# Layer 0 of a two-layer graph network: the store of gathered target rows is issued by ACT behind its copy of their transposes, instead of by SP

## The chip, the cores and the metric

The kernel runs on one core of a Trainium2 chip. The metric is the device time of one execution in microseconds (us). Before the change it is 1650.44 us, the median of three runs (1649.79 to 1656.58). Engines are named PE (TensorE), DVE (VectorE), ACT (ScalarE), POOL (GpSimd) and SP (SyncE, which here only issues DMAs).

## The reference

There are 50000 nodes with rows of 128 floats, and 25000 edges with a source and a target node, sorted by target. Layer 0 is graph attention with 8 heads: the edge's target row gives a query, its source row a key and a value; scores get a softmax over the edges of one target; the weighted values are summed per target. Then residual and layer norm for all rows. Layer 1 is a relational layer with 8 bases, again residual and layer norm.

```
k = (x @ Wk.T + bk); q = (x @ Wq.T + bq); v = (x @ Wv.T + bv)
att = ((q[dst] + edge_weight * rel_att) * k[src]).sum(-1) / sqrt(dk)
e = exp(att - segment_max(att)[dst]); w = e / segment_sum(e, dst)[dst]
h = segment_sum(w * (v[src] @ rel_msg), dst)
x = layernorm(x + relu(h))            # layer 0, then layer 1 in the same frame
```

## The kernel before, in words

Edges are laid out as 128 partitions by T = 196 columns and processed in NG = 49 turns of G = 4 columns. For each turn POOL gathers, one indirect DMA a column, four columns of source rows and then four of target rows from x (line 686) into `ends` (`gathered_f` in the trace), which has two slots, so that turn i reuses the slot of turn i - 2. Before the source half it waits for PE's transposes of turn i - 2 (`t_full`), before the target half for those and for `saved`, the landing of the store of turn i - 2's target rows. That store keeps the target rows of every edge in a DRAM table, `xd_kept[0]`; the residual of layer 0 reads them back much later (`z_f<-xd_kept`, line 727).

PE (line 795) transposes both halves when they have landed. ACT (`copy_ends`, line 896) copies the transposes of the source (e = 0) and then of the target (e = 1) out of PSUM. PE projects them to keys, values and queries (lines 805 to 818), DVE makes the scores (lines 1023 to 1037).

Beside this runs the dense work: all nodes' rows pass in 49 chunks of 512 KB through three buffers `xin`. SP loads a chunk (`load_x`, line 721) when the store of the chunk three before it has landed (`x_out`), DVE takes its statistics (`x_measure`, lines 263 to 275), ACT normalises it (line 908) and issues its store to `x1_table` itself (line 913; `x_table` in the trace). `DENSE_AT` lays two chunks on even turns and one on odd ones until turn 24, then thins out to the end at about turn 41. From turn 20 on SP also writes zeros over `delta_table`, one 512 KB chunk a turn (`clear`, line 743). From turn 24 on every second turn has one of the sum steps (`STEP_AT`), which run on behind turn 48 at their own pace; for them SP reads target rows back (line 727) and saves sums (731) and normalised rows (735).

The order on each engine is written out by hand and is the program order. SP's iteration i is: wait for the target rows of turn i (`dst_in`), issue their store (line 751), then `load_x` of the turn's chunks, then the clear, then the steps' transfers; in the last turn it waits for all stores first. ACT's iteration i is: `copy_ends(i + 1)`, deviations of the chunks, copies of V (918), normalising. After its 392 gathers POOL scatters the 197 columns of layer 0's result into `x1_table` (line 695), four for each finished step (`normed`); layer 1 gathers from that table.

Of the kernel before, what the change touches and what calls it, by code (L numbers as in the profile page):

```python
# [21 lines left out]
G = 4  # L22
NG = T // G
# [542 lines left out]
def within(k):  # L566

    return k if 0 <= k < NG else None


def ends_before(i, e):

    return i + sum(TURNED_AT[g + 2 * (1 - e)] <= i - 2 for g in range(NG))
# [12 lines left out]
def flow0(nc, m):  # L586
# [6 lines left out]
    with ExitStack() as c:  # L593
        new_sem = m["first_sems"]

        def sb(name, shape, dt=F32):
            return c.enter_context(nc.sbuf_tensor(f"{name}_f", shape, dt))
# [4 lines left out]
        def sems(name, n=2):  # L602
            return [sem(f"{name}{k}_") for k in range(n)]

        ends = sb("gathered", [P, 2, 2, G, D])
# [41 lines left out]
        src_in, dst_in, saved = (sems(n) for n in ("src_in", "dst_in", "saved"))  # L647
# [17 lines left out]
        def x_part(d):  # L665
            return LASTP if d == NG - 1 else P

        def x_chunk(table, d):
            return table[d * CHUNK:d * CHUNK + x_part(d) * CH, :].rearrange("(p j) d -> p j d", j=CH)

        def turn_of(g):
            return rows[:, 1 + G * g:1 + G * g + G, :]
# [43 lines left out]
        @block.sync  # L716
        def _(sp):
            def load_x(d):
                if d >= XS:
                    sp.wait_ge(x_out[d % XS], 16 * (d // XS))  # L720
                sp.dma_start(xin[0:x_part(d), d % XS, :, :], x_chunk(m["x"], d)).then_inc(x_in[d % XS], 16)

            def load_end(g):
                if g >= 4:
                    sp.wait_ge(normed, g - 3)
                sp.wait_ge(saved[g % 2], 16 * (g // 2 + 1))
                sp.dma_start(z[:, g % 4, :, :], m["xd_kept"][0][:, G * g:G * g + G, :]).then_inc(xd_in[g % 4], 16)

            def keep(g):
                sp.wait_ge(summed, G * (g + 1))  # L730
                sp.dma_start(m["sums_table"][:, 1 + G * g:1 + G * g + G, :], turn_of(g)).then_inc(kept[g % 4], 16)

            def save(g):
                sp.wait_ge(normed, g + 1)
                sp.dma_start(m["xd_kept"][1][:, G * g:G * g + G, :], turn_of(g)).then_inc(s_saved, 16)

            for d in range(XS):
                load_x(d)
            sp.wait_ge(m["s_pool_done"], 1)
            sp.dma_start(m["sums_table"][:, 0, :], rows[:, 0, :]).then_inc(kept_first, 16)  # L740
            def clear(d):
                np = x_part(d)
                sp.dma_start(x_chunk(m["delta_table"], d), rows[0:np, 0:1, :].to_broadcast([np, CH, D]))\
                    .then_inc(s_cleared, 16)

            for i in range(LAST_TURN + 4):
                k, done, long_done = STEP_AT.get(i - 2), STEP_AT.get(i - 3), STEP_AT.get(i - 4)
                if i < NG:
                    s, u = i % 2, i // 2
                    sp.wait_ge(dst_in[s], 64 * (u + 1))  # L750
                    sp.dma_start(m["xd_kept"][0][:, G * i:G * i + G, :], ends[:, s, 1, :, :]).then_inc(saved[s], 16)
                    if i == NG - 1:
                        for s in range(2):
                            sp.wait_ge(saved[s], 16 * len(range(s, NG, 2)))
                for d in DENSE_AT.get(i, ()):
                    if d >= XS:
                        load_x(d)
                if 0 <= i - CLEAR_FROM < NG:
                    clear(i - CLEAR_FROM)
                if STEP_AT.get(i) == 0:  # L760
                    load_end(0)
                if k is not None and within(k + 1) is not None:
                    load_end(k + 1)
                if done is not None and within(done) is not None:
                    keep(done)
                if long_done is not None and within(long_done - 2) is not None:
                    save(long_done - 2)
            sp.wait_ge(normed, NG - 3)
            sp.dma_start(z[:, NG % 4, 0, :], m["xd_kept"][0][:, 0, :]).then_inc(xd_in[NG % 4], 16)
            sp.wait_ge(normed, NG + 1)  # L770
            sp.dma_start(m["xd_kept"][1][:, T, :], rows[:, FIX, :]).then_inc(s_saved, 16)
            sp.wait_ge(s_saved, 16 * (NG + 1))
            sp.wait_ge(s_cleared, 16 * NG)
# [112 lines left out]
        def _(act):  # L886
            def copy_ends(i):
                s, u = i % 2, i // 2
                for e in range(2):
                    act.wait_ge(t_full[e], ends_before(i, e) + 1)  # L890
                    if i >= 2 and e == 0:
                        last = 2 * (i - 2) + 1
                        act.wait_ge(kv_done[last % KV], last // KV + 1)
                    elif i >= 2:
                        act.wait_ge(q_done, i - 1)
                    nc.scalar.activation(ends_t[:, s, e, :], ps_t[e][:, :], ACT.Copy).then_inc(t_free[e], 1)  # L896

            def x_deviation(d):
                act.wait_ge(x_stats, d + 1)
                nc.scalar.activation(x_sd[0:x_part(d), d % XM, :], x_mv[0:x_part(d), d % XM, 1, :], ACT.Sqrt,  # L900
                                     bias=m["eps_col"][0:x_part(d), :], scale=1.0 / D).then_inc(x_sd_ready, 1)
# [43 lines left out]
            def copy_hot(g):  # L945
# [3 lines left out]
                nc.scalar.activation(hot_t[:, g % 2, :], ps_t[1][:, 0:P], ACT.Copy).then_inc(t_free[1], 1)  # L949

            copy_ends(0)
            for i in range(LAST_TURN + 1):
                k, spread = TURNED.get(i), DENSE_AT.get(i - 1, ())
                turned = k is not None and within(k - 2) is not None
                if i + 1 < NG:
                    copy_ends(i + 1)
# [1256 lines left out]
```

## Time and profile before

| | |
|---|---|
| median of three runs | 1650.44 us (1649.79 to 1656.58) |
| the profiled execution | 1655.61 us, its span 1653.9 |
| DVE, PE, POOL, ACT busy | 82%, 80%, 69%, 56% of the span |
| POOL's gathers of layer 0 | first at 6.7 us, last at 530.4 |
| POOL's scatters of layer 0 | first at 531.6 us, last at 799.1 |

The profile is one execution of the program. A group or an instruction has its busy time, and the idle time of its engine just ahead of it is put down to what came last (its releaser). "issue" is a gap that nothing in the profile explains. A letter q behind an engine (SPq, ACTq) marks what its sequencer does, such as issuing a DMA. PEclk is the share of TensorE's full clock that was granted.

### The profile page before, as it was taken

What the parts mean: (1) busy time and instruction counts of PE and PEld (TensorE: products, weight loads), DVE (VectorE), ACT (ScalarE), POOL (GpSimd) and SP (SyncE); (2) the same over time, 40 slices, a digit from 0 to 9 for tenths busy, and PEclk for the clock granted to TensorE, in tenths of its full rate; (3) what the DMA queues carried; (4) which work ended last, traced back from release to release, by engine and by line L of the source; (5) the groups of instructions that cost most, each with busy time, mean ns of one, the idle gap of its engine ahead of it and who ended that gap; (6) DMA issues with size and microseconds to landing.
All of it is one profiled execution on the core that took longest, in us unless ns stands there. A gap on an engine that the chain in (4) does not pass through costs nothing.

```text
span 1653.9 us, 26969 instructions
## 1 busy us (share of the span) xinstructions
PE 1322.3 (80%) x7117; PEld 1009.6 (61%) x7117; DVE 1358.5 (82%) x5739; ACT 933.8 (56%) x2450; POOL 1139.2 (69%) x1199
## 2 busy tenths in 40 slices
PE   4777877868888487286499999999999848988893
PEld 3555555545666375275377777777777637777672
DVE  6676867686866897796389999999999967999995
ACT  1666666664544365264135555556557624888885
POOL 6776766767777777777755777777777749566630
PEclk9888887789988655555799999999999958999997
DMA  4666668887765498265234444444444456888862
GB/s 135 201 217 217 196 211 248 263 266 225 224 204 171 146 330 278 89 205 171 81 96 129 143 144 144 144 144 141 138 150 136 149 181 247 304 296 292 288 227 90
DMA packets 234441, 316.92 MB, mean 192 GB/s; under 512 B 27002, under 2 KB 156870, under 8 KB 234288
## 3 DMA queue, kind: packets, MB, share of 16 engines
q1 hardware_dynamic: 188312, 207.29, 39.9%
q0 software_dynamic: 31488, 56.69, 11.6%
q10 hardware_dynamic: 14488, 51.22, 7.8%
q8 instruction: 58, 0.95, 0.2%
q14 instruction: 95, 0.78, 0.1%
HBM read 168.82 MB, written 154.13 MB: 195 GB/s over the span
## 4 chain that ended last, share of the span: by engine, by line
DVE 32%; PE 30%; DMA 9%; POOL 9%; issue 9%; ACT 8%; SPq 1%; ACTq 1%; DVEq 0%; POOLq 0%
PE ps_p_g L1464 13%; POOL gathered_f L686 7%; PE ps_x_g L1468 5%; DMA gathered_f<-in_x,gather_idx 3%; ACT xin_f L908 3%; DVE even_g L1725 3%; DMA xd_kept<-gathered_f 3%; PE ps_u_o L2032 3%; DVE odd_g L1725 3%; PE ps_qkv_f L809 2%; DVE rows L1196 2%; DMA x_table<-xin_f 2%; ACT rows L2064 2%; DVE rows L2149 2%; DVE st_f L263 2%
## 5 line engine op out<-in xcount | busy, mean ns | idle before, releaser
L686 POOL DMA_INDIRECT gathered_f<-in_x,gather_idx x392 | 373.1, 952 | 155.1 <-issue 110.9
L1464 PE MATMUL ps_p_g<-bases_sb_g,gathered_t_g 128*128 128x384 f32 (+1 forms) x1176 | 376.5, 455 | 2.7 <-DVE odd_g L1725 0.9
L1464 PEld LDWEIGHTS ps_p_g<-bases_sb_g,gathered_t_g 128*128 128x128 f32 x1176 | 206.6, 190 | 113.1 <-DVE odd_g L1725 13.3
L1357 POOL DMA_INDIRECT delta_table<-rows,scatter_idx x197 | 207.4, 1053 | 63.2 <-issue 56.6
L1384 POOL DMA_INDIRECT gathered_g<-x_table,gather_idx x196 | 191.7, 978 | 83.5 <-issue 57.3
L695 POOL DMA_INDIRECT x_table<-rows,scatter_idx x197 | 201.7, 1024 | 65.7 <-issue 62.5
L1725 DVE SCALAR_TENSOR_TENSOR even_g<-ps_p_g,coef,even_g 128x128 f32<-128x128 f32 x588 | 205.5, 349 | 50.5 <-ACT odd_g L1550 49.7
L2177 POOL TENSOR_TENSOR rows<-rows,a_all_o 128x256 f32<-128x256 f32 x196 | 160.9, 854 | 110.1 <-DMA rows<-delta_table 91.7
L1725 DVE SCALAR_TENSOR_TENSOR odd_g<-ps_p_g,coef,odd_g 128x128 f32<-128x128 f32 x588 | 203.8, 347 | 0.0
L1549 ACT ACTIVATE even_g<-ps_p_g,coef 128x128 f32<-128x128 f32 x196 | 71.9, 367 | 167.9 <-PE ps_p_g L1464 139.3
L2064 ACT ACTIVATE rows<-rows,shift_o,rstd_o 128x128 f32<-128x128 f32 x392 | 160.3, 483 | 2.0 <-ACT rows L2064 1.4
L908 ACT ACTIVATE xin_f<-xin_f,x_shift_f,x_rstd_f 128x128 f32<-128x128 f32 (+1 forms) x392 | 156.6, 482 | 5.7 <-ACT xin_f L908 5.7
L795 PE MATMUL ps_t_f<-ident,gathered_f 128*128 128x128 f32 x392 | 67.6, 300 | 113.2 <-DMA gathered_f<-in_x,gather_idx 98.2
L1468 PEld LDWEIGHTS ps_x_g<-xg_g 128*128 128x128 f32 (+1 forms) x784 | 119.5, 194 | 36.4 <-issue 23.9
L1468 PE MATMUL ps_x_g<-xg_g 128*128 128x129 f32 (+1 forms) x784 | 120.5, 277 | 23.9 <-DMA xg_g<-x_table 23.9
L809 PE MATMUL ps_qkv_f<-wkv_sb,gathered_t_f 128*128 128x256 f32 x392 | 137.1, 482 | 0.0
L1023 DVE SCALAR_TENSOR_TENSOR q_sb_f<-rel_att_all,ew_sb,ps_qkv_f 128x128 f32<-128x128 f32 x196 | 54.9, 343 | 88.1 <-PE ps_qkv_f L818 87.9
L795 PEld LDWEIGHTS ps_t_f<-ident,gathered_f 128*128 128x128 f32 x392 | 47.3, 152 | 127.2 <-DMA gathered_f<-in_x,gather_idx 112.8
L896 ACT ACTIVATE gathered_t_f<-ps_t_f 128x512 f32<-128x512 f32 x98 | 56.0, 596 | 113.7 <-PE ps_t_f L795 98.7
L2032 PE MATMUL ps_u_o<-w_scaled_o,x_t_o 128*128 128x128 f32 x784 | 115.7, 292 | 0.0
L2032 PEld LDWEIGHTS ps_u_o<-w_scaled_o,x_t_o 128*128 128x128 f32 x784 | 96.9, 194 | 22.6 <-issue 22.6
L784 PE MATMUL ps_qkv_f<-ident 128*128 128x128 f32 x768 | 105.8, 284 | 0.0
(363 smaller groups left out, 2918.2 us busy)
## 6 DMA issues: line engine op xcount, KB each, us to landing
sums_table<-rows SPq DMA_DIRECT2D x98, 256.0 KB, 4.6
xin_f<-in_x SPq DMA_DIRECT2D x48, 512.0 KB, 4.2
x_table<-xin_f ACTq DMA_DIRECT2D x48, 512.0 KB, 4.5
delta_table<-rows SPq DMA_DIRECT2D x48, 512.0 KB
xg_g<-x_table SPq DMA_DIRECT2D x48, 512.0 KB, 4.5
rows<-x_table SPq DMA_DIRECT2D x48, 512.0 KB, 5.5
rows<-delta_table SPq DMA_DIRECT2D x48, 512.0 KB, 6.7
out<-rows ACTq DMA_DIRECT2D x48, 512.0 KB, 6.0
```

The costliest lines, as they stand in the source:

```text
L686: nc.gpsimd.indirect_dma_start(out=ends[:, s, e, j, :], out_offset=None, in_=m["x"][:, :], in_offset=bass.IndirectOffsetOnAxis(ap=gather_i ...
L695: nc.gpsimd.indirect_dma_start(out=m["x1_table"][:, :], out_offset=bass.IndirectOffsetOnAxis(ap=scatter_idx[:, col:col + 1], axis=0), in_= ...
L809: last = mm(ps_kv[b][:, j, :], ends_t[:, s, 0, a:a + P], m["wkv_sb"][:, :], start=False, stop=True, skip_group_check=True)
L908: last = nc.scalar.activation(xin[0:np, s, j, :], xin[0:np, s, j, :], ACT.Identity, bias=x_shift[0:np, d % XM, j:j + 1], scale=x_rstd[0:np ...
L1357: nc.gpsimd.indirect_dma_start(out=m["delta_table"][:, :], out_offset=bass.IndirectOffsetOnAxis(ap=scatter_idx[:, col:col + 1], axis=0), i ...
L1384: nc.gpsimd.indirect_dma_start(out=ends[:, i % 4, j, :], out_offset=None, in_=m["x1_table"][:, :], in_offset=bass.IndirectOffsetOnAxis(ap= ...
L1464: mm(ps_p[:, j % 2, k, 0:b - a], ends_t[:, i % 2, j * P:(j + 1) * P], bases_sb[:, a:b], start=True, stop=True).then_inc(based[k][j % 2], 1)
L1468: return mm(out, lhs_t, rhs, start=False, stop=False, skip_group_check=True)
L1725: return stt(out, product(j, b), coef[:, t, b:b + 1], out, ALU.mult, ALU.add)
L2032: last = mm(ps_u[:, s, j, :], x1_t[:, s, j * P:(j + 1) * P], w_scaled[:, :], start=False, stop=True, skip_group_check=True)
L2064: last = nc.scalar.activation(y[:, s4, j, :], z[:, s4, j, :], ACT.Identity, bias=shift[:, s4, j:j + 1], scale=rstd[:, s4, j:j + 1])
L2177: last = nc.gpsimd.tensor_tensor(delta[:, s8, j:j + 2, :], delta[:, s8, j:j + 2, :], a_all[:, :].unsqueeze(1).to_broadcast([P, 2, D]), ALU ...
```

## The change

The wait of SP for the target rows and its store are taken out of SP's loop; the wait for all stores in the last turn stays. ACT issues the store of the same rows with the same semaphore, directly behind its copy of their transposes. ACT needs no wait of its own for the rows: the transposes that it copied were made from them.

```diff
             for i in range(LAST_TURN + 4):
                 k, done, long_done = STEP_AT.get(i - 2), STEP_AT.get(i - 3), STEP_AT.get(i - 4)
-                if i < NG:
-                    s, u = i % 2, i // 2
-                    sp.wait_ge(dst_in[s], 64 * (u + 1))
-                    sp.dma_start(m["xd_kept"][0][:, G * i:G * i + G, :], ends[:, s, 1, :, :]).then_inc(saved[s], 16)
-                    if i == NG - 1:
-                        for s in range(2):
-                            sp.wait_ge(saved[s], 16 * len(range(s, NG, 2)))
+                if i == NG - 1:
+                    for s in range(2):
+                        sp.wait_ge(saved[s], 16 * len(range(s, NG, 2)))
                 for d in DENSE_AT.get(i, ()):
...
                     nc.scalar.activation(ends_t[:, s, e, :], ps_t[e][:, :], ACT.Copy).then_inc(t_free[e], 1)
+                    if e == 1:
+                        act.dma_start(m["xd_kept"][0][:, G * i:G * i + G, :], ends[:, s, 1, :, :])\
+                            .then_inc(saved[s], 16)
```

## Rows read from the trace of the kernel before

**Rows 1.** The gathering line 686: durations, then its engine's idle time by releaser

```profile
L686 POOL DMA_INDIRECT gathered_f<-in_x,gather_idx x392: 938/944/1475, 6.7 to 530.4; - x196
  issue: 110.9, 364
  DMA xd_kept<-gathered_f: 37.4, 19
...
  PE ps_t_f L795: 3.2, 8
```

**Rows 2.** POOL's timeline: start, duration, instruction, [idle before it, releaser]

```profile
220.52 0.94 POOL L686 DMA_INDIRECT gathered_f<-in_x,gather_idx  x1 [8.34 <-DMA xd_kept<-gathered_f]
...
344.55 0.94 POOL L686 DMA_INDIRECT gathered_f<-in_x,gather_idx  x1 [7.57 <-DMA xd_kept<-gathered_f]
```

**Rows 3.** SP's own waits from 0 to 560 us: total, times, longest

```profile
SPq L721 <- DMA x_table<-xin_f: 260.7, 39, 12.7
SPq L751 <- DMA gathered_f<-in_x,gather_idx: 159.0, 22, 12.5
```

**Rows 4.** SP's timeline around the stores of turns 17 and 28

```profile
208.44 5.40 SPq L721 DMA_DIRECT2D xin_f<-in_x  x2
213.89 0.43 SPq L751 DMA_DIRECT2D xd_kept<-gathered_f  x1
...
337.02 1.59 SPq L751 DMA_DIRECT2D xd_kept<-gathered_f  x1
```

**Rows 5.** ACT's timeline, copies of turns 17, 18, 28 and 29

```profile
208.90 1.09 ACT L896 ACTIVATE gathered_t_f<-ps_t_f 128x512 f32<-128x512 f32 x2 [0.49 <-ACT xin_f L908]
...
214.31 1.08 ACT L896 ACTIVATE gathered_t_f<-ps_t_f 128x512 f32<-128x512 f32 x2 [0.48 <-ACT xin_f L908]
...
330.94 1.09 ACT L896 ACTIVATE gathered_t_f<-ps_t_f 128x512 f32<-128x512 f32 x2 [0.46 <-ACT xin_f L908]
...
336.68 1.09 ACT L896 ACTIVATE gathered_t_f<-ps_t_f 128x512 f32<-128x512 f32 x2 [0.49 <-ACT xin_f L908]
```

**Rows 6.** The chain of waits from 200 to 222 us: shares, and one piece

```profile
by line: ACT xin_f L908 42.7%; DMA x_table<-xin_f 25.6%; DMA xd_kept<-gathered_f 19.8%; ACT rows L918 5.0%; issue 3.7%; ACTq L913 3.1%; ACT gathered_t_f L896 2.9%; ACT x_sd_f L900 2.2%; SPq L721 1.5%; DVE x_st_f L263 0.9%; DVE x_mv_f L272 0
...
213.86 5.62 DMA x_table<-xin_f
```

**Rows 7.** The scattering line 695: durations, and its engine's idle time by releaser

```profile
L695 POOL DMA_INDIRECT x_table<-rows,scatter_idx x197: 982/982/1568, 531.6 to 799.1; - x197
...
  ACT rows L935: 3.2, 1
```

**Rows 8.** SP's store, line 751: duration in ns and landing, each min/median/max

```profile
L751 SPq DMA_DIRECT2D xd_kept<-gathered_f x49: 319/431/1639, 22.5 to 533.5; - x49
...
DMA to landing us min/median/max: 2.0/4.4/8.0
```

**Rows 9.** ACT's issue of the x chunks' stores, line 913

```profile
L913 ACTq DMA_DIRECT2D x_table<-xin_f x49: 325/326/481, 48.2 to 496.1; - x49
```

**Rows 10.** ACT's longest wait from 57 to 350 us: total, times, longest

```profile
ACT x_sd_f L900 <- DVE x_mv_f L275: 49.6, 24, 7.2
```

**Rows 11.** Stretches: length, busy PE, PEld, DVE, ACT, POOL, clock, DMA share, GB/s

```profile
57.00:350.00 293.00, 219.77 (x1122) 154.90 (x1122) 213.56 (x986) 188.02 (x468) 197.16 (x209) 0.84 0.73 232
350.00:450.00 100.00, 80.91 (x485) 59.68 (x485) 73.14 (x305) 48.95 (x122) 75.92 (x80) 0.94 0.71 227
```

**Rows 12.** DVE's wait for loaded x chunks from 0 to 560 us

```profile
DVE x_st_f L263 <- DMA xin_f<-in_x: 6.0, 3, 2.2
```

**Rows 13.** The last turn on SP, ACT and DVE

```profile
533.51 0.32 SPq L751 DMA_DIRECT2D xd_kept<-gathered_f  x1
...
537.04 0.60 ACT L896 ACTIVATE gathered_t_f<-ps_t_f 128x512 f32<-128x512 f32 x1 [0.71 <-PE ps_t_f L795]
...
563.12 0.66 DVE L1139 SCALAR_TENSOR_TENSOR z_f<-rows,z_f 128x512 f32<-128x512 f32 x1
```

**Rows 14.** The page's DMA issues: KB each, median us to landing

```profile
xin_f<-in_x SPq DMA_DIRECT2D x48, 512.0 KB, 4.2
```

## The prediction

> **What bounds the kernel now.** No engine is busy for more than 82% of the span, so the averages decide nothing. The view of the gathering line on POOL does. Layer 0 gathers 392 times, from 6.7 to 530.4 us, and POOL stood idle ahead of them for 110.9 us of ordinary gaps (0.30 us each), for 37.4 us in 19 waits until a store of target rows had landed (xd_kept<-gathered_f), and for 3.2 us on PE [rows 1]. A gather of 0.944 us and a gap of 0.30 make 9.97 us for the eight of a turn. With every gap taken off, the 19 waits hold 37.4 - 19 x 0.30 = 31.7 us of true stall, and PE 3.2 - 8 x 0.30 = 0.8. Seven waits hold it: POOL's timeline has 2.25, 2.52, 4.49, 2.15, 8.34, 6.39 and 7.57 us, ahead of the target gathers of turns 5, 9, 13, 17, 19, 23 and 30 (each waits for the store two turns before); two of them are shown [rows 2].
>
> Why is a store late? SP's own waits up to 560 us are 260.7 us in 39 waits at load_x for a normalised chunk to land, and 159.0 us in 22 waits at the store for the gather [rows 3]. SP works in order, and load_x stands between two stores. Turn 17 shows it whole: SP issued its two load_x from 208.44 on, over 5.40 us, and the store at 213.89 right behind the second [rows 4]; ACT had copied both transposes of that turn at 208.90 to 209.99 [rows 5], so the rows had lain in SBUF for longer still. The chain of waits between 200 and 222 us is ACT normalising (43%), the landing of x chunks (26%) and of stores (20%): the x traffic reaches POOL through SP's order [rows 6].
>
> **After the gathers nothing is bought or lost.** POOL goes straight into 197 scatters, 531.6 to 799.1 us, and waits there for ACT once, 3.2 us [rows 7]; layer 1 starts when the last has landed. The sum steps that feed the scatters start behind turn 48. Both shift with the end of the gathers, so a microsecond taken there is one of the kernel.
>
> **The change part by part.**
>
> 1. SP loses 49 waits for the gather and 49 issues of a median 0.431 us [rows 8]. SP's issue time is worth nothing; what counts is that the store no longer stands behind load_x.
>
> 2. ACT gains 49 issues. Its x_table issue takes 0.326 us [rows 9], with what lies around it 0.40 of ACT's order; 49 x 0.40 = 19.6 us. Lower bound of the cost 0: between 57 and 350 us ACT waits 24 times, 49.6 us, for the x statistics of DVE alone [rows 10]. Upper bound 19.6, every issue on the path. That stretch holds 209 gathers, 26.1 turns, and 188.0 us of ACT [rows 11]: 7.2 us a turn, 0.5 for x_table issues, 0.4 new, 8.1 of POOL's 10. I take 1 us, nearest to the row of waits, which is far larger than what is added in the stretch (10 us). Queued behind the issue are the x deviation and the copies of V, which DVE's scores wait for; where the cover is gone they are 0.4 us later in that turn.
>
> 3. The store now goes out behind the second copy of its turn. I put the end of that copy, as it stands in the seven stalls, plus 0.05 us and a landing, against the moment at which POOL would have been there unstalled (start, less the wait, plus 0.30). For the landing I take 6.3 us: in the stalls of stores 17 and 28 POOL restarts 6.6 and 7.5 us behind the issue [rows 2, 4], 0.7 of it POOL's own restart, so 5.9 and 6.8; the median of all 49 is 4.4 [rows 8], but the late ones follow a 512 KB transfer closely, and will on ACT's queue too. For stores 3, 7, 11, 15, 17, 21, 28: 59.7 against 62.1; 101.9 against 104.3; 146.1 against 146.5; 189.2 against 190.7; 216.3 against 212.5; 259.1 against 260.5; 338.4 against 337.3. Five are in time; two are 3.8 and 1.1 us late, with 0.4 each for the restart 5.7 us returned. Bounds: landing 2.0, nothing returned; landing 8.0, the longest of the 49, about 10.
>
> 4. The stalls were also breathing space in which PE, DVE and ACT caught up. From 57 to 350 us PE was busy 219.8 and DVE 213.6 us, 8.4 and 8.2 a turn, and from 350 to 450 us POOL ran 80 gathers in 100 us unhindered [rows 11]; but the 1.5 x chunks a turn belong to the first stretch only. There ACT's double turn (two copies, two chunks of 3.2, their issues) comes to some 10.4 us and a single one to 5.4, with two new issues 16.6 of 20. Late copies recover: behind those of turn 17 the next pair follows after 5.4 us, behind turn 28's after 5.7 [rows 5]. I take 3 us returned, between 0 and 19 (the last is a pace of 10.7 for 27 turns).
>
> 5. Loads and clears of SP no longer wait for the gather. Loads are already issued when a buffer is free, so 0; bounds a gain of 6 (DVE's three waits for a load, 6.0 us [rows 12]) and a loss of 4 (clears that come earlier beside the gathers, where DMA is 73% busy; one more microsecond for each of the four clears in the stretch before turn 24).
>
> 6. The last turn: ACT's second copy starts at 537.04, SP's store went at 533.51 [rows 13], so SP, which waits for all stores there, resumes 4.1 us later relative to the gathers. Behind it stand a clear and a z load that DVE uses at 563.12. Cost 0; 4.1 without that cover.
>
> Sum: 31.7 + 0.8 removed, 5.7 + 3 + 1 returned, 22.8, say 23 us. The profiled execution took 1655.6 us (its span 1653.9 and 1.7 around it) and becomes 1632.6. It lies 5.2 above the median of the three runs, inside their spread, so the same 23 come off the median: 1650.4 - 23 = 1627.4 us.
>
> **A rule that speaks against it.** The row has POOL waiting 37.4 us for stores, of which no part is SP's issue time: 49 issues of 0.431 are 21 us in the whole phase [rows 1, 8]. The Trainium skill, "DMA: Bandwidth & Descriptors", section "Issuing engines are not separate DMA queues", says that transfers issued from SP, ACT or POOL end on the same 16 engines and interleave, so spreading them saves only issue time; by that rule the sum would be nothing, 1650 us. The trace agrees on bandwidth, but the stall here is a foreign wait ahead of the store in SP's order.
>
> **Rivals.**
>
> A. The wait is exchanged (no change). The x chunks' round trip, not SP's order, sets the pace, and POOL waits for ACT's late copies instead. For it: the chain's 43% of ACT and 26% of chunk landings [rows 6]; a buffer of xin returns every two turns, and the trip (load 4.2 [rows 14], some 4.7 for the statistics of two chunks, 7 for normalising them, landing 5.6 in the chain) is near two turns' 20 us. Against it: in the stalls of stores 17 and 28 ACT's copies ended 3.9 and 5.0 us ahead of SP's issue [rows 4, 5]. Gain 0 to 8: 1642 to 1650.
>
> B. Slower. ACT is the pace of turns 3 to 30, and its new issue lies on it ahead of V and the x chunks: A's zero, and 27 x 0.40 = 10.8 us lost, 1661. It decides from where copy end plus landing passes POOL's return (three groups of four gathers, 15.3 us, so a copy that ends 9 us behind the turn's last gather) in most turns. In the seven worst it does so in two.
>
> C. Full gain, 32 us: 1618. For it: the quick recovery of ACT [rows 5] and landings near 4.4. Against it: the two late stores of step 3.
>
> D. Half gain, 12 us: 1638. The 13 double turns return about 1.5 us each, because each meets POOL without a pause behind the last.
>
> **How the numbers follow.** Forecast (17 to 29 us) 0.45, C 0.17, D 0.20, A 0.13, B 0.05. No change is what a measurement of this kernel can't tell apart, within 0.5%, 1642.2 to 1658.7. Forecast, C and D are faster, 0.82; A is no change with some edge of D, 0.14; B is slower, 0.04. The range, 1614 to 1643, reaches from the full gain plus a little of the granted clock (0.84 in the first stretch, 0.94 in the next [rows 11]) to where A begins.
>
> **What would show it.** Right: POOL's waits for xd_kept fall from 37.4 us to 15 or less with the gaps in them; gathers end near 508 instead of 531 us and scatters near 777 instead of 800; a turn takes 10.2 us; SP still waits for x_table, but nobody for SP. Step 3 is wrong if the store lands above 7 us on ACT's queue or the long waits stay; step 2 if ACT's waits for statistics vanish; step 4 if waits of POOL for PE or stores grow in turns where there were none. As a whole it is wrong if the gathers end after 520 us, or early with the scatters still ending near 800.

## The result: 0.9921 of before, a little over half of the gain that was forecast

The changed kernel takes 1638.98 us, the median of 11 runs (1635.71 to 1646.3), beside 1655.64 of the kernel before on the same chips. The ratio, which uses all runs, is 0.9921, 95% interval 0.9903 to 0.9938: 13 us, between 10 and 16. (The means of the same runs lie 13.3 us apart, the two medians 16.7.) The forecast was 23 us and the time it gives is 1627.4. The number is that of rival D (12 us, 1638), but not its mechanism: D took some 1.5 us from each of 13 double turns, and what came is two large stalls and a few small ones. The profiled execution took 1642.46 us, its span 1640.8, 13.1 less than before.

First the gathering line again, with the change: durations, then the idle time of its engine by releaser.

```profile
L686 POOL DMA_INDIRECT gathered_f<-in_x,gather_idx x392: 938/944/1442, 7.0 to 518.5; - x196
  issue: 113.1, 371
  DMA xd_kept<-gathered_f: 23.1, 15
...
  PE ps_t_f L791: 2.0, 5
```

It answers to [rows 1]. The last gather starts at 518.5 us instead of 530.4. POOL's waits for the store hold 23.1 - 15 x 0.30 = 18.6 us above the gaps; they held 31.7. Forecast were 5.7 and 3 in such waits. The two large waits left, and what SP waits for:

```profile
213.92 0.94 POOL L686 DMA_INDIRECT gathered_f<-in_x,gather_idx  x1 [7.52 <-DMA xd_kept<-gathered_f]
...
494.39 0.94 POOL L686 DMA_INDIRECT gathered_f<-in_x,gather_idx  x1 [6.45 <-DMA xd_kept<-gathered_f]
```

```profile
SPq L721 <- DMA x_table<-xin_f: 289.7, 40, 33.4
...
SPq L743 <- DMA xd_kept<-gathered_f: 9.7, 1, 9.7
```

The first stall is that of turn 19 again [rows 2], nearly as long as before; the second, of turn 46, has no counterpart before. SP still waits for x chunks, now without anyone behind it, and 9.7 us for all stores in turn 48. The scatters (line 695) follow the gathers without loss, and ended 11.6 us earlier than in [rows 7]:

```profile
L695 POOL DMA_INDIRECT x_table<-rows,scatter_idx x197: 981/982/1613, 519.7 to 787.5; - x197
  issue: 62.7, 195
  DMA sums_table<-rows: 0.3, 1
  ACT rows L934: 0.3, 1
```

So the question is why 18.6 us of stall are left. ACT's timeline ahead of the first, and the chain of waits that leads to it (start, duration, what):

```profile
200.38 3.17 ACT L907 ACTIVATE xin_f<-xin_f,x_shift_f,x_rstd_f 128x128 f32<-128x128 f32 x8
203.59 0.33 ACTq L912 DMA_DIRECT2D x_table<-xin_f  x1
203.96 3.18 ACT L907 ACTIVATE xin_f<-xin_f,x_shift_f,x_rstd_f 128x128 f32<-128x128 f32 x8 [0.41 <-ACT xin_f L907]
207.18 0.33 ACTq L912 DMA_DIRECT2D x_table<-xin_f  x1
207.60 0.60 ACT L892 ACTIVATE gathered_t_f<-ps_t_f 128x512 f32<-128x512 f32 x1 [0.46 <-ACT xin_f L907]
207.71 0.33 ACTq L894 DMA_DIRECT2D xd_kept<-gathered_f  x1
208.10 0.59 ACT L892 ACTIVATE gathered_t_f<-ps_t_f 128x512 f32<-128x512 f32 x1
```

```profile
203.96 3.19 ACT xin_f L907 x8
...
207.71 5.46 DMA xd_kept<-gathered_f
...
213.92 0.94 POOL gathered_f L686
```

The copies of turn 17 start at 207.60, against 208.90 before [rows 5]: only 1.3 us earlier. POOL had lost 3.8 us to earlier stalls instead of 10.2 and was there at 213.92 - 7.52 + 0.30 = 206.7 us, against 212.5 before. The store took 5.46 us to land.

ACT ahead of the second stall, around the store of turn 44:

```profile
480.35 0.48 ACTq L912 DMA_DIRECT2D x_table<-xin_f  x1
480.93 0.60 ACT L892 ACTIVATE gathered_t_f<-ps_t_f 128x512 f32<-128x512 f32 x1 [0.61 <-ACT xin_f L907]
481.04 0.34 ACTq L894 DMA_DIRECT2D xd_kept<-gathered_f  x1
481.42 0.59 ACT L892 ACTIVATE gathered_t_f<-ps_t_f 128x512 f32<-128x512 f32 x1
```

The x_table store at 480.35 is that of the last chunk, 106 partitions and 424 KB. The target rows' store stands 0.7 us behind it in the same queue. POOL came back at 494.39, so with the 0.7 us of its restart the store had landed at about 493.7, 12.6 us after its issue. The last event on the store's semaphore is at 493.63 and says the same; by such events the median of the 49 is 4.9 and the longest of the others 9.7. DMA was not full in most of this time (length of the stretch, busy PE, PEld, DVE, ACT, POOL, clock, DMA share, GB/s), though from 490 to 494 us its share was 0.72:

```profile
480.00:490.00 10.00, 7.84 (x51) 5.99 (x49) 9.69 (x35) 2.76 (x6) 6.11 (x7) 0.96 0.46 132
```

### The profile page after: what moved, and what is told of

It reads as the page before. It is cut to its first block, busy times and chain, and to the rows that moved or that the text cites. A ratio compares the mean times of both kernels' runs of the same rounds, so it can differ in the third digit from the quotient of the medians.

```text
span 1640.8 us, 26969 instructions
## 1 busy us (share of the span) xinstructions
PE 1324.1 (81%) x7117; PEld 1014.4 (62%) x7117; DVE 1355.4 (83%) x5739; ACT 932.4 (57%) x2450; POOL 1137.3 (69%) x1199
## 3 DMA queue, kind: packets, MB, share of 16 engines
q0 software_dynamic: 31488, 56.69, 12.4%
## 4 chain that ended last, share of the span: by engine, by line
DVE 32%; PE 30%; POOL 12%; issue 9%; DMA 7%; ACT 7%; SPq 1%; ACTq 1%; DVEq 0%; POOLq 0%
PE ps_p_g L1463 14%; POOL gathered_f L686 11%; PE ps_x_g L1467 5%; DMA gathered_f<-in_x,gather_idx 3%; DVE even_g L1724 3%; DVE odd_g L1724 3%; PE ps_u_o L2031 3%; DVE rows L1195 2%; ACT rows L2063 2%; ACT xin_f L907 2%; DVE rows L2148 2%; DVE st_f L263 1%; DVE rows L2141 1%; POOL x_table L695 1%; DVE st_o L1918 1%
## 5 line engine op out<-in xcount | busy, mean ns | idle before, releaser
L1463 PEld LDWEIGHTS ps_p_g<-bases_sb_g,gathered_t_g 128*128 128x128 f32 x1176 | 207.7, 191 | 114.0 <-DVE odd_g L1724 13.2
L2176 POOL TENSOR_TENSOR rows<-rows,a_all_o 128x256 f32<-128x256 f32 x196 | 155.2, 825 | 113.7 <-DMA rows<-delta_table 95.3
L780 PE MATMUL ps_qkv_f<-ident 128*128 128x128 f32 x768 | 110.1, 291 | 0.0
```

What stands on the lines that cost most here:

```text
L1463: mm(ps_p[:, j % 2, k, 0:b - a], ends_t[:, i % 2, j * P:(j + 1) * P], bases_sb[:, a:b], start=True, stop=True).then_inc(based[k][j % 2], 1)
L2176: last = nc.gpsimd.tensor_tensor(delta[:, s8, j:j + 2, :], delta[:, s8, j:j + 2, :], a_all[:, :].unsqueeze(1).to_broadcast([P, 2, D]), ALU ...
```

## The experiments

Each was timed in five rounds against the kernel before. The column "stall" is POOL's wait for the store of target rows less 0.30 us for each time, from the trace; "last gather" is its start. One edit moves some 6 us and the intervals are 3 to 7 us to each side, so single edits are read from the traces and the large ones from the times.

Each trace is one execution, and executions differ. That of a_split was the fastest of its runs (1632.33 us, median 1639.20), that of a_thirds the slowest (1661.50, median 1651.45). Kernels that are the same up to the last chunk show how far the early stall scatters (all of the stall but the wait behind the last chunk's store): 12.4 us in both the change and a_split, 15.8 in a_measure and 10.4 in a_split_measure, 5.4 in a_order and 8.4 in a_split_order. A difference of 5 us in the early stall can be scatter.

| kernel | ratio to before (95%) | stall, us | last gather, us |
|---|---|---|---|
| before | 1 | 31.7 | 530.4 |
| the change | 0.9921 (0.9903 to 0.9938) | 18.6 | 518.5 |
| a_split | 0.9921 (0.9893 to 0.9950) | 12.4 | 510.8 |
| b_split | 0.9974 (0.9938 to 1.0010) | 31.3 | 530.2 |
| a_measure | 0.9915 (0.9887 to 0.9942) | 20.6 | 521.1 |
| a_split_measure | 0.9864 (0.9837 to 0.9891) | 10.4 | 512.2 |
| a_order | 0.9921 (0.9885 to 0.9956) | 12.7 | 515.1 |
| a_split_order | 0.9885 (0.9852 to 0.9918) | 8.4 | 511.3 |
| a_half | 0.9844 (0.9802 to 0.9886) | 5.9 | 509.6 |
| a_even | 1.0220 (1.0177 to 1.0263) | 2.3 | 502.1 |
| a_thirds | 0.9950 (0.9922 to 0.9978) | 23.7 | 526.8 |
| b_dummy | 1.0025 (0.9997 to 1.0053) | 26.1 | 530.6 |
| a_slots3 | 0.9830 (0.9792 to 0.9867) | 0 | 499.2 |
| b_slots3 | 0.9868 (0.9827 to 0.9909) | 2.2 | 504.7 |
| a_all | 0.9860 (0.9819 to 0.9902) | 0 | 500.1 |
| a_slots3_split | 0.9834 (0.9799 to 0.9870) | 0 | 501.2 |

**The last chunk's store in two parts: a_split and its control b_split.**

```diff
-                    act.dma_start(x_chunk(m["x1_table"], d), xin[0:np, s, :, :]).then_inc(x_out[s], 16)
+                    for a, b in ((0, 96), (96, np)) if d == NG - 1 else ((0, np),):
+                        act.dma_start(x_chunk(m["x1_table"], d)[a:b, :, :], xin[a:b, s, :, :]).then_inc(x_out[s], 16)
```

> The changed kernel, but the store of the last x chunk (106 partitions, issued by ACT) is split into one of 96 and one of 10 partitions. Theory: the 106 partition store moves on few DMA rings and takes long, and the target rows' store of turn 44, issued 0.7 us behind it on the same queue (481.04 us), lands only at about 493.6; POOL's wait of 6.45 us at 494.39 is that. Split, this wait goes to 0.3, the gathers end some 6 us earlier (about 513 instead of 519.4), and the kernel gains 5 to 7 us over the changed one: 0.988 to 0.990 of before. Rival (the store of turn 44 is slow because DMA is crowded by clears and sums): wait and time as in the changed kernel, 0.992.

> The kernel before with the last x chunk's store split into 96 and 10 partitions. There the target rows' store is on SP's queue and not behind it. Theory: no change, 0.998 to 1.002. If the split helps on its own account (POOL's later waits, DVE's wait for the last chunk), it gains some 5 us here too, 0.997 or less.

In a_split, POOL's wait of 6.45 us near 494 is gone; the waits for the store that are left above 0.5 us all lie ahead of 430 us:

```profile
208.80 0.94 POOL L686 DMA_INDIRECT gathered_f<-in_x,gather_idx  x1 [6.13 <-DMA xd_kept<-gathered_f]
289.55 0.94 POOL L686 DMA_INDIRECT gathered_f<-in_x,gather_idx  x1 [1.17 <-DMA xd_kept<-gathered_f]
344.76 0.94 POOL L686 DMA_INDIRECT gathered_f<-in_x,gather_idx  x1 [5.51 <-DMA xd_kept<-gathered_f]
425.64 0.94 POOL L686 DMA_INDIRECT gathered_f<-in_x,gather_idx  x1 [0.76 <-DMA xd_kept<-gathered_f]
```

The stall falls by 6.2 us, the size of the wait that went, and the gathers end 7.7 us earlier. The span was 1630.6 us, 10.2 below the change's, but in a run that was the fastest of seven; the measured ratio does not show the 5 to 7 us that were expected (0.9921 with or without). In the kernel before the same split leaves stall and last gather where they were.

Why the store behind the last chunk's was late, the events on the semaphores show. (An event is one increment of the semaphore on the DMA's side. A store that goes out in 16 parts gives one event for each part that has landed.) In the trace of the change all of the 16 events of the target rows' store but two came by 484.80 us, and these two at 493.43 and 493.63. The 424 KB store ahead of it has one event 0.6 us behind its issue and then only two, at 492.11 and 492.64: it took 12.3 us to land and the late parts came right behind it. In a_split its two parts have 26 later events, the last at 478.28, 3.4 us behind the first issue, and the target rows' store landed 2.15 us after its own. a_order, a_half and a_measure have the same picture as the change (landings after 11.2, 11.8 and 12.4 us). The Trainium skill, "DMA: Bandwidth & Descriptors", section "Why a DMA increments its semaphore by 16 and not by 1", says that a DMA from SP or ACT is spread over the largest number of engines up to 16 that divides its outer dimension; by that rule 106 partitions would use 2 engines, 96 use 16 and 10 use 10. The trace agrees: 2 late events unsplit, 26 split.

In the kernel before, the 424 KB store was as slow (issued 496.06, landed 509.39), but SP issued nothing in the first 10.9 us of it and its next store of target rows landed after 3.2 us. So b_split shows that the slow store costs nothing where no needed store follows it closely. It does not show that SP's queue would have been safe. In a_thirds SP issued a load 3.7 us behind the slow store, and its last two events came 3.5 us after the other 14 (445.62 after 442.07), while the store on ACT's queue had to wait for the whole of the slow one (451.00 after 450.20). What cost 6 us is the place right behind that store; another queue might have softened it, which no run tests.

**Statistics ahead of the weights: a_measure, and with the split a_split_measure.** In turns 7, 14 and 21 DVE's `weights_end` moves behind `x_measure`.

```diff
-                if i in PIECE_ENDS:
+                if i in PIECE_ENDS and i >= FIRST_STEP:
                     weights_end(PIECE_ENDS.index(i))
...
                 for d in DENSE_AT.get(i, ()):
                     x_measure(d)
+                if i in PIECE_ENDS and i < FIRST_STEP:
+                    weights_end(PIECE_ENDS.index(i))
```

> The changed kernel, but DVE takes the statistics of the turn's x chunks ahead of the closing of a piece's softmax weights (turns 7, 14 and 21) instead of behind it. Theory: the 7.52 us wait of POOL at 213.92 us comes from DVE's 6.9 us of weights ahead of the two chunks of turn 14, which makes ACT wait 7.25 and 2.09 us for statistics and so copy and store turn 17 late; the wait shrinks to 2 us or less, the gathers end 4 to 6 us earlier, 0.989 of before. Rival (the round trip of the x chunks through three buffers paces ACT): the wait moves to other turns, the sum of POOL's waits for the store stays at 18 to 20 us above the gaps, 0.992.

> Both edits on the changed kernel. If the two stalls are independent their gains add: 10 to 12 us over the changed kernel, 0.985 to 0.986 of before, POOL's waits for the store under 8 us above the gaps. If the buffer round trip is the pace, only the split's 6 us, 0.988.

My first theory of the early stalls fell: the long one stayed, at 211.16 us with 7.86, and the stall as a whole was no smaller (20.6 us). DVE's weights ahead of the statistics are not what makes ACT late there. The combination's 0.9864 is better than the split's 0.9921, but the traces show only 2 us less stall and a last gather 1.4 us later, so that difference is not explained and may be scatter.

**ACT's order: a_order.** The second chunk of a double turn is normalised behind the next turn's copies.

```diff
                 if i + 1 < NG:
                     copy_ends(i + 1)
+                for d in late_one:
+                    x_normalise(d, 0, CH)
+                late_one = ()
...
-                for d in spread[1:]:
-                    x_normalise(d, 0, CH)
+                late_one = spread[1:]
```

> The changed kernel, but ACT normalises the second x chunk of a double turn behind the next turn's two copies instead of ahead of them. Theory 1 (ACT's order: the copies and the store queue behind 3.6 us of normalising): the store goes out 3 us earlier after double turns, POOL's waits for it between 100 and 350 us fall from 12.4 us above the gaps to 5 or less, 0.989 of before. Theory 2 (the x chunks' round trip through three buffers, with ACT waiting for statistics): the chunk leaves 1.2 to 1.5 us later, which lengthens the round trip; the waits stay or grow, 0.992 to 0.996.

The early long stall is gone. ACT now stores turn 17's target rows ahead of 3.2 us of normalising:

```profile
197.67 0.33 ACTq L912 DMA_DIRECT2D x_table<-xin_f  x1
198.10 0.60 ACT L892 ACTIVATE gathered_t_f<-ps_t_f 128x512 f32<-128x512 f32 x1 [0.46 <-ACT xin_f L907]
198.21 0.33 ACTq L894 DMA_DIRECT2D xd_kept<-gathered_f  x1
198.59 0.59 ACT L892 ACTIVATE gathered_t_f<-ps_t_f 128x512 f32<-128x512 f32 x1
199.07 3.18 ACT L907 ACTIVATE xin_f<-xin_f,x_shift_f,x_rstd_f 128x128 f32<-128x128 f32 x8
```

Its waits above 0.5 us before 350 are 0.78, 1.42, 1.11 and 3.24; the one behind the last chunk's store is 7.61. So of 12.7 us of stall 7.3 are the last chunk's and 5.4 the early ones, against 12.4 in the change. In a_split_order below, with the same order, the early ones hold 8.4. Theory 1 so holds for 4 to 7 of the 12.4 us, the smaller figure being within the scatter of the early stall. POOL's waits for PE grew by 2 us above the gaps. Its time was not better (0.9921), though its gathers ended 3.4 us earlier than the change's. Its span was 1643.7, and from the first gather of layer 1 to the end of the span it took 1643.7 - 786.9 = 856.8 us, where the change took 1640.8 - 790.6 = 850.2. Such differences behind layer 0 are as large as what single edits of this size move.

**Both: a_split_order.**

> The changed kernel with the last x chunk's store split and the second chunk of a double turn normalised behind the next copies. If the two causes are independent and complete, POOL's waits for the store are under 6 us above the gaps in all (18.6 in the changed kernel), the gathers end at 505 to 509 us and the time is 0.985 to 0.987 of before. If the stalls only move, as they did with the statistics ahead of the weights, the gathers end at 512 or later, 0.989 or more.

The stall is 8.4 us and the last gather 511.3: the two causes carry 10.2 of the 18.6 us. That is less than both alone would give (6.2 and 7.0 of the early ones, 13.2), and I expected under 6; the 3 us between them are within the scatter. Waits of 4.23 at 280.55 and 2.83 at 425.64 are left, and 1.28 for PE at 266.62. Some of the early stall seems to move on when one wait goes.

**Half of ACT's normalising: a_half.** ACT normalises four of a chunk's eight columns and stores the others as loaded, so its output is not the reference's.

```diff
-                for j in range(j0, j1):
+                for j in range(j0 + 2, j1) if j1 - j0 == CH // 2 else range(j0 + 4, j1):
```

> The changed kernel with ACT normalising only half of the columns of each x chunk (four of eight; the others are stored as they were loaded, so the output is not the reference's). Everything else, statistics, loads and stores, is as it was. It takes 1.5 us a chunk, 3.1 in a double turn, off both ACT's order and the round trip. If either paces the early stalls they vanish: POOL's waits for the store above the gaps under 3 us before 350 us, the stall of turn 44 stays (about 6 us), gathers end at 505 to 509 us, 0.985. If the gathers' and stores' landings set them, 12 us stay, 0.991.

Before 350 us no wait for the store is longer than a gap; all 5.9 us of stall are the last chunk's (6.18 at 485.67). Of its waits for PE 4.4 us lie above the gaps, 0.5 in the change. The early stalls come from the time that ACT spends on the x chunks, through its order or through the chunks' round trip. The loads and stores, which were not made smaller, do not set them by themselves.

**Spreading the chunks: a_even and a_thirds.**

```diff
-        n = 2 - i % 2 if i < FIRST_STEP else 1 + i % 2 if i < FIRST_STEP + 4 else i % 2
+        n = 1                      # a_even
+        n = 1 + (i % 3 == 0)       # a_thirds
```

> The changed kernel with one x chunk in every turn instead of two and one in alternation up to turn 24 and one in two later. No double turns; the round trip of a buffer has three turns, 30 us, for the same work. Theory: the early stalls of POOL for the store (143 to 346 us, 12.4 us above the gaps) come from double turns and x buffers, and vanish; the one of turn 44 stays or moves to the last chunk's turn, which is now turn 48, where no gather follows; gathers end near 501 to 505 us. But dense work now reaches to the end, beside the sum steps: 2 to 6 us may come back there; 0.984 to 0.988. Rival (PE or the gathers' landing set the early stalls): the stalls stay, 0.992 or worse.

> The changed kernel with x chunks laid 2, 1, 1 on the turns until they are all placed, at turn 36 (before: 2, 1 until turn 24 and thinner to turn 41). Double turns are 13 in 37 instead of 14 in 27, so buffers have more time for the round trip and the last chunk's slow store comes about turn 37. Theory: early stalls fall to under 5 us above the gaps; the stall by the last chunk's store stays but moves to turn 38 or 39; time 0.986 to 0.990. Rival: the denser dense work beside the sum steps from turn 24 on gives it back, 0.992 or more.

Without double turns the early stalls are gone but for one of 2.2 us at 346, as expected (2.3 us in all), and the time is a surprise: 2.2% slower, where 0.984 to 0.988 was expected. POOL's waits between 500 and 600 us say why:

```profile
POOL x_table L695 <- DMA x_table<-xin_f: 60.7, 1, 60.7
```

The scatters may start only when the last chunk has landed, which is now 60.7 us behind the last gather; 12 of them are its slow store, which ACT issued at 550.86 us. The scatters start 44 us later than in the change (563.7), and the span is 39.8 longer. a_thirds missed: 23.7 us of stall. Its double turns run on beside the sum steps of ACT (from turn 24), and waits of 5.78, 4.20 and 3.46 us appear at 282, 380 and 435 us. A fourth, 7.13 us at 452, is that of the last chunk's store again: issued at 434.45 and landed at 450.20, with the target rows' store 1.0 us behind it, which landed after 15.6. So where the work of ACT lies seems to matter too, and not only how often it doubles; no run separates the two.

**The issue on ACT alone: b_dummy.**

```diff
                     nc.scalar.activation(ends_t[:, s, e, :], ps_t[e][:, :], ACT.Copy).then_inc(t_free[e], 1)
+                    if e == 1:
+                        act.dma_start(m["spare"][i], ident[:, :]).then_inc(s_spare, 16)
```

> The kernel before, with SP's store untouched, and ACT issues in addition a small DMA (64 KB of the identity to a spare DRAM tensor, nobody waits for it until the end) at the place where the change puts the store. It measures the issue on ACT by itself. My prediction's step 2: about 1 us slower, 1.0006 (0 to 3 us). Rival B: every issue of turns 3 to 30 lies on the path, 10.8 us slower, 1.0065. If ACT's order does not matter at all: 1.000.

0.5 us gained to 8.8 lost, middle 4; the last gather is 0.2 us later. My 1 us is inside, the 10.8 us of rival B is not. (Its stall is 5.6 us lower than before's, and POOL's waits for PE, ordinary gaps and start together 4.8 us higher; one trace does not tell that from scatter.)

**A third slot for target rows: a_slots3, b_slots3, a_all, a_slots3_split.** To make room, `head` and `tail` of the last steps lie in `q_sb`, which is dead by then.

```diff
-        ends = sb("gathered", [P, 2, 2, G, D])
+        ends = sb("gathered", [P, 2, G, D])
+        ends_d = sb("gathered_d", [P, 3, G, D])
...
                     if u > 0:
-                        pool.wait_ge(t_full[e], ends_before(i - 2, e) + 1)
+                        pool.wait_ge(t_full[e], ends_before(i - 2 - e, e) + 1)
```

> The changed kernel with three slots instead of two for gathered target rows (the source rows keep two), so that a store has one turn, 10 us, longer to land before POOL reuses the slot. Theory (late copies on ACT are passing peaks behind which it catches up): POOL's waits for the store fall from 23.1 us to gaps, no new wait of equal size for PE, the gathers end at 500 to 504 us instead of 519.4, 0.981 to 0.983 of before. Rival (the x chunks' round trip and ACT pace the phase): the waits come back as waits for PE's transposes, or the gathers end early and the scatters' end does not follow; 0.988 to 0.992.

> The kernel before, SP issuing the stores, with the same three slots. Theory: SP's store was never more than 9 us late, so the third slot hides the queueing behind load_x just as well as the change does: waits for the store fall from 37.4 us to gaps, 0.980 to 0.984, the same as or slightly better than the changed kernel with three slots. Rival (SP's position of the store matters beyond the slot): clearly slower than the changed kernel with three slots, 0.99.

> The changed kernel with the last chunk's store split, statistics ahead of the weights, and three slots. If the slots alone remove the waits, this is no better than three slots alone, 0.981 to 0.983. If something other than POOL's wait for the store is left that the two edits relieve (ACT's order, PE's wait for ACT), it is some us better.

> Three slots for target rows, and the last x chunk's store split. With three slots POOL has 10 us more for the store, so the slow store ahead of turn 44's no longer matters and the split adds nothing: gathers end at 500 us as with three slots alone, 0.981 to 0.985. If the split still gains (POOL or DVE later on), 0.980 or less.

The gathering line with the change and three slots has no wait for the store above the ordinary gaps of 0.30 us:

```profile
L686 POOL DMA_INDIRECT gathered_d_f<-in_x,gather_idx x196: 940/944/1433, 12.0 to 499.2; - x196
  issue: 115.5, 379
  DVE gather_idx L425: 3.7, 1
  PE ps_t_f L791: 2.4, 8
  DMA xd_kept<-gathered_d_f: 1.2, 4
```

With SP's store as before and three slots, little is left:

```profile
L686 POOL DMA_INDIRECT gathered_d_f<-in_x,gather_idx x196: 940/944/1414, 12.2 to 504.7; - x196
  issue: 113.4, 372
  PE ps_t_f L795: 5.6, 10
  DMA xd_kept<-gathered_d_f: 4.9, 9
```

a_slots3 at 0.983 has the lowest ratio: 28 us below before (22 to 34) and some 15 below the change, whose interval does not touch its own. POOL gathers at its own pace, 499.2 us against the 498 or so that gaps and gathers alone give from 7 us on, and nothing else in the phase is slower than that: the waits did not come back for PE. The slot alone (b_slots3) does more than the change alone (last gather 504.7 against 518.5); the change on top is worth 5.5 us of gathers, which the times (0.983 and 0.9868) do not tell apart; b_slots3 was expected at 0.980 to 0.984. Beside three slots no gain of the split or of the statistics' order can be measured. The slow store is still there (issued 464.02, landed 475.95, the target rows' store behind it after 12.2 us), and POOL no longer waits for it.

## Why the prediction was wrong, by its steps

- **The bound and where the time lies: right.** POOL's waits for the store were the price, microseconds taken from the gathers came through (11.9 at the last gather, 11.6 at the scatters' end, 13.1 in the span), and the whole 31.7 us can be had by another edit: with three slots the last gather starts 31.2 us earlier.
- **Step 1, SP's order: right.** SP's waits for x chunks grew from 260.7 to 289.7 us and POOL's waits shrank. But the third slot shows that SP's place mattered mainly because two slots left POOL too little time: with three, SP's store leaves 2.2 us of stall.
- **Step 2, the issue on ACT: right as far as it can be measured**, 4 us with -0.5 to 8.8 from b_dummy, against 1 forecast. The sign that would have spoken against it did not come: ACT's waits for statistics from 57 to 350 us are 58.8 us, and were 49.6.
- **Step 3, the landing behind ACT's copy: this failed by comparison with the wrong clock.** I put ACT's copies of the old trace against the old trace's POOL, less one stall at a time. But POOL's earlier stalls went too, while ACT's copies did not come earlier by the same: at turn 19 POOL came 5.8 us earlier (206.7 for 212.5) and the copies it depended on 1.3 us (207.6 for 208.9). Forecast were 5.7 us returned, and with step 4's 3 us, 8.7 in the early turns; measured are 12.4: 7.2 at turn 19 (forecast 4.2), 0.4 at turn 30 (forecast 1.5) and 4.8 in four waits at 143, 165, 187 and 275 us, where this step had none. The landing of store 17, taken as 6.3 us, was 5.5. a_half shows the time of ACT's normalising as the cause, and a_order its position ahead of the copies for 4 to 7 us of it.
- **Step 4, breathing space: the right mechanism, too small**, as it is the same term as that of step 3. "Late copies recover" held for the next turn, not for a POOL that arrives 6 us sooner.
- **Step 3 again, the landing: this failed by 6.2 us.** It took 6.3 us for every late store, at most 8.0, and looked at the seven old stalls alone. The store of turn 44 took 12.6 us, behind the last chunk's store of 106 partitions, a place that no step had looked at (a_split). Step 5 is about SP's loads and clears and has no such cost in it; what it is worth by itself no run separates.
- **Step 6, the last turn: right.** SP waited 9.7 us there and nobody for SP.

Together 3.7 and 6.2 us are 9.9, the difference between the 23 us of the sum and the 13.1 of the span. That it fits to a tenth is luck: the sum also holds 1 us for step 2 and 0.8 for PE, of which 0.3 came, and the gathers themselves ended only 11.9 us earlier. Rival A was right in part: POOL does wait for ACT where it waited for SP, for 12.4 of 31.7 us. Rival C's full gain took a third slot. D's number came, with other terms than its own. The paragraph that speaks against the change would have had no gain. The mean rate of DMA did stay (192 GB/s before, 193 after), but 13 us were gained, and the gathers of b_slots3, which leaves SP all its issues, end 25.7 us earlier: issue time is not what was saved.

What stays open: 8.4 us of stall with both causes treated, of which I only know that the early stalls go when ACT normalises half as much; how much of it is ACT's order and how much the round trip of the x buffers, no run separates, since there was no room for a fourth buffer.

## What to carry to other kernels

When a stall is taken out of a chain, the next engine's times do not move with it: compare the late engine's old times with the freed engine's new ones, shifted by the sum of the stalls removed so far. Before moving a transfer to another queue, list every transfer that goes out just ahead of it, the odd-sized last one too, and look at what each takes to land and not at the median. And where a wait is for a buffer to come free, try one more slot before reordering the issuers.

## What the runs showed of the hardware

A store of 424 KB from 106 partitions took 12.3 us to land and held back the next store on ACT's queue to 12.6 us, where the median of the 49 is 4.9. Only 2 of the held store's 16 events were late, and they came within 1 us of the slow store's end. As 96 and 10 partitions the same 424 KB landed in 3.4 us and held back nothing (2.15 us for the next store).

And ACT's queue issued the target rows' store at 481.04, ahead of the start of the second copy at 481.42 that precedes it in the program; in turn 17 it was 207.71 and 208.10. Where the second copy itself waited for PE, both started at 490.55. In these rows the DMA, which has no wait of its own, goes out when the sequencer reaches it and not when the activation before it has ended, so the store went out 1 us earlier than I had put it.
